# Loops on boundaries of 256 instructions, and a second node block that is always summed, in a two-layer graph network

**Profile.** The page is one execution under the profiler, slowest core; times in us unless marked ns, Lnnn a source line. Parts: engine busy times, 40 slices in busy tenths (PEclk is TensorE's granted clock), DMA queues, the critical chain, the costliest instruction groups (busy, mean ns, idle before and its releaser), DMA issues.

```text
span 4822.0 us, 70463 instructions
## 1 busy us (share of the span) xinstructions
PE 3531.0 (73%) x18552; PEld 2949.6 (61%) x18553; DVE 2594.1 (54%) x3877; ACT 1001.2 (21%) x1570; POOL 2408.3 (50%) x2363
## 2 busy tenths in 40 slices
PE   6999999999999489656666665765555655656554
PEld 2899999999999478545445554554444444444443
DVE  3789898898888777545555322223223333333223
ACT  2445454445444434200000000001000000000000
POOL 0555555565555000355555565555554555555554
PEclk9999999999999799878888888887788888888777
DMA  2666666666666055434443543333222222222222
GB/s 100 183 177 182 175 180 175 178 176 174 178 174 175 23 174 210 154 111 127 118 120 117 125 129 114 118 114 93 77 72 65 70 64 66 73 74 75 67 75 89
DMA packets 325571, 595.29 MB, mean 123 GB/s; under 512 B 76984, under 2 KB 196136, under 8 KB 325416
## 3 DMA queue, kind: packets, MB, share of 16 engines
q0 software_dynamic: 137984, 411.19, 30.3%
q1 hardware_dynamic: 187432, 182.29, 11.4%
HBM read 477.86 MB, written 115.41 MB: 123 GB/s over the span
## 4 chain that ended last, share of the span: by engine, by line
PE 48%; another core or an unknown queue 16%; issue 15%; DVE 11%; DVEq 6%; ACT 2%; DMA 1%; SPq 0%; POOL 0%; ACTq 0%; POOLq 0%
PE pa L599 21%; PE pc L590 8%; PE pg L675 3%; PE pu L675 3%; PE pu L576 3%; PE pg L565 3%; PE pu L572 2%; DVE onehot L850 2%; DVEq L243 2%; PE pc L675 1%; DVE key L999 1%; PE pc L585 1%; DVE tops L996 1%; DVE acc L873 1%
## 5 line engine op out<-in xcount | busy, mean ns | idle before, releaser
L397 POOL DMA_INDIRECT fa<-proj,gslot x1568 | 1561.0, 996 | 1661.1 <-DVE gslot L1044 1183.1
L599 PE MATMUL pa<-fa,onehot 128*128 128x258 f32 x4776 | 1367.8, 442 | 1110.5 <-DVE acc L873 462.5
L599 PEld LDWEIGHTS pa<-fa,onehot 128*128 128x128 f32 x4776 | 1022.0, 221 | 1431.7 <-issue 719.5
L379 POOL DMA_INDIRECT fa<-ptab,slot x784 | 842.9, 1075 | 711.9 <-issue 341.5
L882 DVE TENSOR_TENSOR acc<-acc,pa 128x258 f32 x392 | 165.8, 423 | 941.8 <-remote 493.1
L590 PEld LDWEIGHTS pc<-ws,hr 128*128 128x128 f32 x4704 | 617.9, 188 | 20.6 <-issue 2.5
L590 PE MATMUL pc<-ws,hr 128*128 128x256 f32 x4704 | 627.6, 282 | 1.8 <-issue 1.8
L873 DVE TENSOR_TENSOR acc<-acc,pa 128x258 f32 x205 | 86.9, 424 | 556.0 <-remote 282.7
L850 DVE SCALAR_TENSOR_TENSOR onehot<-iota,base,src_f 128x512 f32<-128x512 f32 x377 | 268.2, 749 | 77.7 <-issue 72.5
L435 ACT ACTIVATE hr<-pu 128x512 fp32r<-128x512 f32 x392 | 212.9, 595 | 356.6 <-remote 213.9
L837 DVE SCALAR_TENSOR_TENSOR hr<-pu,hr 128x1024 fp32r<-128x1024 f32 x196 | 239.4, 1221 | 75.4 <-ACT hr L435 75.0
(11 more groups left out here) (129 smaller groups left out, 3605.5 us busy)
## 6 DMA issues: line engine op xcount, KB each, us to landing
proj<-fa SPq DMA_DIRECT2D x400, 256.0 KB
fa<-in_ea_t SPq DMA_DIRECT2D x392, 128.0 KB
fa<-proj,gslot POOLq DMA_INDIRECT x1568
fa<-ptab,slot POOLq DMA_INDIRECT x784
fa<-in_Wrel SPq DMA_DIRECT2D x32, 256.0 KB
ptab<-fa SPq DMA_DIRECT2D x25, 256.0 KB, 2.0
res<-in_x SPq DMA_DIRECT2D x1, 3072.0 KB, 14.8
out<-res SPq DMA_DIRECT2D x4, 768.0 KB
```

Source lines behind the costliest of these rows:

```text
L379: pool.indirect_dma_start(pbuf[:, n % 2, j, :], None, ptab[:, :], bass.IndirectOffsetOnAxis(ap=slot[:, n, j:j + 1], axis=0)).then_inc(s_ga ...
L397: pool.indirect_dma_start(gbuf[:, n, j, 0:H], None, proj[k - 1][:, :], bass.IndirectOffsetOnAxis(ap=gslot[:, n, j:j + 1], axis=0)).then_in ...
L599: last = nc.tensor.matmul(pa[:, bank, 0:width], keys[:, at, j, :], rows[:, j, :], start=(n == 0), stop=(n == len(todo) - 1))
```

**Starting point.**

| | before |
|---|---|
| time, median of 3 runs (lowest to highest) | 4798.91 us (4786.8 to 4803.03) |
| profiled execution, its own time | 4824.11 us |
| its span in the profile | 4822.0 us |
| busy: TensorE, VectorE, GpSimd, ScalarE | 73%, 54%, 50%, 21% |
| mean granted clock of TensorE | 0.882 |

**Task.**

```python
# first layer, h = relu(layernorm(x))
ei = concat([h[src], edge_attr])
msg = sigmoid(ei @ Wg + bg) * (relu(ei @ W1 + b1) @ W2 + b2)
x = x + layernorm(segment_sum(msg, dst) + h) * gamma + beta
# second layer, h = relu(layernorm(x))
proj = einsum('ni,rio->rno', h, W)                  # Wf forward, Wb backward
m = proj[etypes, src] + bias                        # backward: proj[etypes, dst]
m_forward = segment_sum(m * norm[:, None], dst)     # backward: summed by src
x = x + 2 * (h @ loop_weight) + self_bias + m_forward + m_backward
```

**Modification.** Eight loops of the source are placed with their start on a boundary of 256 instructions (`quads` serves GpSimd in all three stages and TensorE in the backward gather); the forward gather's loops on TensorE and VectorE are not among them. In the backward gather (k = 2) every supertile has at least two blocks in its window: `windows(1)` caps the first block at NB - 2 and raises the last to the first plus one. So the second block's sum, its keys and its addition lose their condition; a third block keeps one. At the end of a gather stage VectorE also waits for its last further addition.

```diff
+        def loop(eng, first, end):
+            eng.addr_align(256)
+            return eng.Fori(first, end)
...
         def quads(eng):
...
-            with eng.Fori(1, ST // GS) as i:
+            with loop(eng, 1, ST // GS) as i:
...
             def sum_further(k, par, rows, width, w):
                 lo, hi, wx = w
-                with pe.If(hi > lo):
-                    with pe.Fori(lo + 1, hi + 1) as b:
-                        pe.wait_ge(s_xadd[k], wx + b)
-                        pe.wait_ge(s_xoh[k], wx + b)
-                        products(k, 1 - par, 2, rows, width).then_inc(s_xagg[k], 1)
+                def sum_block(b):
+                    pe.wait_ge(s_xadd[k], wx + b)
+                    pe.wait_ge(s_xoh[k], wx + b)
+                    products(k, 1 - par, 2, rows, width).then_inc(s_xagg[k], 1)
+                if k == 2:
+                    sum_block(lo + 1)
+                with pe.If(hi > lo + (k == 2)):
+                    with pe.Fori(lo + 1 + (k == 2), hi + 1) as b:
+                        sum_block(b)
...
             def windows(k):
...
+                if k == 1:
+                    link(nc.vector.tensor_scalar(first_neg, first_neg, float(2 - NB), None, ALU.max))
+                    link(nc.vector.tensor_scalar(extra, first_neg, -1.0, 1.0, ALU.mult, ALU.add))
+                    link(nc.vector.tensor_tensor(last, last, extra, ALU.max))
...
             def add_sums(k, s, par, keys, width, w):
...
+                if k == 2:
+                    compare_next()
+                    add_own_block()
+                    add_rest()
+                else:
+                    with dve.If(hi > lo):
+                        compare_next()
+                    add_own_block()
+                    with dve.If(hi > lo):
+                        add_rest()
...
-                    with dve.Fori(1, ST // GS) as i:
+                    with loop(dve, 1, ST // GS) as i:
...
-                add_sums(k, ST - 1, 1, keys, AW, windows_of(dve, k - 1, ST - 1, 1)[0])
+                w = windows_of(dve, k - 1, ST - 1, 1)[0]
+                add_sums(k, ST - 1, 1, keys, AW, w)
+                dve.wait_ge(s_xadd[k], w[2] + w[1] + 1)
                 dve.wait_ge(s_add[k], ST)
```

More of the change, by code:

```diff
@@ L469, in _ @@
             l0_quad(0, first=True)
-            with act.Fori(1, ST // GS - 1) as r:
+            with loop(act, 1, ST // GS - 1) as r:
                 l0_quad(r)
@@ L508, in _ @@
             relations(0, True, every=True)
-            with act.Fori(1, NQ // 4) as i:
+            with loop(act, 1, NQ // 4) as i:
                 relations(i, True, every=True)
-            with act.Fori(NQ // 4, NQ // 2 - 1) as i:
+            with loop(act, NQ // 4, NQ // 2 - 1) as i:
                 relations(i, True)
@@ L647, in _ @@
             l0_pair(1, first=True)
-            with pe.Fori(2, ST // 2) as i:
+            with loop(pe, 2, ST // 2) as i:
                 l0_pair(i)
@@ L873, in add_block, with add_own_block, compare_next, add_rest @@
                     nc.vector.tensor_tensor(t, t, pa[:, 1 - par, 0:width], ALU.add).then_inc(s_xadd[k], 1)
-                with dve.If(hi > lo):
-                    compare(k, 2, bounded(dve, lo + 1), s, keys).then_inc(s_xoh[k], 1)
[L877 to L883, removed]
+                def add_own_block():
+                    dve.wait_ge(s_xadd[k], wx + lo + 1)
+                    if past(s, 1):
+                        dve.wait_ge(s_add[k], s)
+                    dve.wait_ge(s_agg[k], s + 1)
+                    t = acc[:, bass.ds(lo, 1), 0:width].rearrange("p o f -> p (o f)")
+                    nc.vector.tensor_tensor(t, t, pa[:, par, 0:width], ALU.add).then_inc(s_add[k], 1)
+                def compare_next():
+                    compare(k, 2, bounded(dve, lo + 1), s, keys).then_inc(s_xoh[k], 1)
+                def add_rest():
                     with dve.If(hi > lo + 1):
@@ L946, in _ @@
             l0_pair(1, first=True)
-            with dve.Fori(2, ST // 2 - 1) as i:
+            with loop(dve, 2, ST // 2 - 1) as i:
                 l0_pair(i)
@@ L1033, in _ @@
             forward_relations(0)
-            with dve.Fori(1, NQ // 4) as i:
+            with loop(dve, 1, NQ // 4) as i:
                 forward_relations(i)
```

**Effect.** Run time went up by 1.9%.

| | before | after |
|---|---|---|
| time, median of 8 runs (lowest to highest) | 4800.97 us (4786.8 to 4811.56) | 4891.48 us (4877.25 to 4902.94) |
| ratio, 95% interval | | 1.0188 [1.0168, 1.0209] |
| profiled execution: own time, span | 4824.11, 4822.0 us | 4880.48, 4878.7 us |
| further sums in the backward gather | 181 | 210 |
| its first to last addition of a first block | 1431.5 us | 1476.6 us |

What follows compares the result with a forecast made beforehand. The prediction took VectorE's code-loading stops in the backward gather's serial sums as the removable loss, with GpSimd's gathers as the floor. 4799 - 400 + 30 was given as about 4440 us; it predicted 4450 us, range 4330 to 4740.

Steps and rivals of the forecast that it cites:

- the reading of the stop: Backward gather: VectorE's 9.5 us stop each round is code loading; placed, it vanishes or shrinks, recovering most of 461.8 us.
- the sum: Whole kernel: 4799 - 400 + 30, given as about 4440 us.
- the sum's floor of 20 us a round: Backward gather: sixteen gathers on GpSimd take 20.0 us a round, so the round falls from 30.7 only to 21 or 23.
- The conditionals: VectorE's backward gather loop: with its place fixed and conditionals gone, the stop should vanish or shrink; no separate size given.
- The added sums: Backward gather: 16 to perhaps 50 one-block supertiles sum two, about 1.4 us each, up to 70 us, partly hidden.
- the first stage: First stage, TensorE busy 1371 of 1460 us: gains next to nothing.
- strongest other way: Backward gather: stop only moves to another instruction of the round, extra sums come on top, 4850 us; slower given 0.11.

**Why the prediction was wrong.**

The forecast was 4450 us; 4891.48 us was measured, slower instead of faster.

**What fell is the reading of the stop.** The prediction saw VectorE stand for 9.5 us in each round of four supertiles, at one fixed instruction, with no engine named as the cause, and took it for loading of VectorE's code; placed and shortened, the loop was to lose most of 461.8 us of such waits. They stayed: 459.0 us after, in the same place of the round. Three measurements speak against code. The transfers of the kind "instruction" number two in 1400 us of that stage before and none after. With the loops placed and nothing else changed the kernel took 4856.43 us, about 51 us more than before. And the changed kernel with a quarter of GpSimd's indirect gathers, and every instruction of TensorE and VectorE in its place, had no remote wait left and took 4344.6 us. With all the gathers but a quarter of their bytes it took 4876.5 us, as the changed kernel does. So VectorE did not lack code in these stops: it waited for TensorE's release, which comes late while GpSimd issues its gathers. Why the release is late stays open.

That the kernel without stops lands within the forecast range (4330 to 4740 us) bears out that they are worth hundreds of microseconds, but not the sum: that kernel also lacks three quarters of the gathers, on which the sum's floor of 20 us a round rested. The sum itself was added wrongly by 11 us: 4799 - 400 + 30 is 4429, not 4440.

By the Trainium skill, "Runtime: NRT & Kernel Launch", Instruction fetch mechanics, a branch whose target is not in the two code pages at hand waits for a fetch. The rounds of this stage don't show that: VectorE's loop body is 151 instructions before the change, and no page is fetched in its rounds. The entry of the first layer's placed loop agrees with it: VectorE stands there for 13.5 us and goes on just after a packet of code.

**Better evidence was at hand.** "Remote" says only that the profile found nobody who ended a wait; it doesn't say that the engine lacked code. The DMA view has the instruction queues in lines of their own, for any stretch, and they rule the reading out. The trace's own semaphore records also tell what VectorE waited for: TensorE's sum of the second block ends at 4035.28 us in the round that the prediction looked at, but its release is recorded at 4045.36 us, 2.3 us after the last gather of the run left GpSimd (4042.11 + 0.95). VectorE's addition starts 0.2 us behind the release, at 4045.56 us: nothing of its own holds it up.

**The conditionals.** The prediction counted them with the placing. An undisturbed supertile of two blocks takes 4.45 us with and without them, since VectorE decides its branches while TensorE still multiplies.

**The added sums were sized well.** 16 to 50 supertiles were expected to gain a block at 1.4 us each, up to 70 us, partly hidden, and 30 us went into the sum. There are 29 (210 further sums for 181), an estimated 1.7 us each undisturbed. In the traces the supertiles that gained a block take 2.7 us more each, 76 us in all, with the whole change and with this part alone; the rest of the stage gave part of it back. With this part alone the median was 37 us higher (ratio 1.0076 [1.0048, 1.0104]).

**The price of the placing was left out.** The prediction let the first stage gain next to nothing. It loses: at the entry of its loop TensorE stands for 10.6 us and VectorE for 13.5, once, and the stage takes 13.5 us more. VectorE goes on there 0.31 us after a packet of code has landed: by the trace it waits for code where the change placed a loop, and not where the prediction looked. The prediction's strongest other way (the stop stays, moved to another instruction, the sums come on top, 4850 us) was right in its sign and its second part; the stop did not move, and the price of the placing was missing.

**The main cause, then:** the change removes no wait on the path, and pays twice. Placing the loops alone costs about 51 us (ratio 1.0102 [1.006, 1.0144]) and always summing the second block alone about 37 us; together 88 of the 91 us measured. Of the 51 us, the gap at the first layer's entry is shown: with only the first layer's three loops placed the kernel took 4833.9 us, 30 us more, and its trace has the first layer 18.7 us longer. With only the other five loops placed the loss was 18 us (ratio 1.0037 [1.0012, 1.0061]). Some 30 to 40 us of the placing are thus outside that gap, and where they go isn't settled. The kernels with placed loops load 159 to 168 packets of code in their traces, the two without 155 and 156; what the packets other than those of the first layer's entry cost wasn't measured.

**What to carry to other kernels.**

Before a repeated stop is put down to code, look whether the instruction queues move anything in that stretch; a loop that stays loaded has nothing to gain from being placed, and entering it at a new place can cost some ten microseconds, while its code is loaded. A branch on an engine that waits for another is free, so making its work unconditional only adds that work, here to a serial chain. And a round whose stops go away with a quarter of the gathers asks for fewer or otherwise spread gathers, not for shorter code; no run here tried either with the right sums.

**What the runs showed of the hardware.**

TensorE's release can come far behind its last matmul. In the rounds of the backward gather it came 0.01 to 0.02 us after the matmul's recorded end where GpSimd's run of indirect DMAs had just begun, and mostly about 10 us after, in places 11, where some eight to ten of a run of sixteen had been issued back to back. The timeline after, GpSimd and TensorE in the round shown above:

```profile
4060.14 3.75 PE L604 MATMUL pa<-fa,onehot 128*128 128x258 f32 x16 [0.70 <-DVE acc L888]
...
4070.72 0.94 POOL L402 DMA_INDIRECT fa<-proj,gslot  x1 [0.30 <-issue]
4074.26 0.42 DVE L888 TENSOR_TENSOR acc<-acc,pa 128x258 f32 x1 [9.49 <-remote]
...
4074.73 3.81 PE L604 MATMUL pa<-fa,onehot 128*128 128x258 f32 x8 [10.84 <-DVE acc L888]
```

The products end at 4063.89 us and VectorE goes on 2.6 us after the run's last gather. The effect doesn't depend on the bytes (69 or 17 GB/s) and is gone with a quarter of the DMAs; what holds the release back wasn't found, and the matmuls' ends are modelled, so it may be the matmul itself that is late. The stops cost clock as well: after ten idle microseconds TensorE's eight matmuls take 3.81 us at a granted clock of 0.50, the 1.2 GHz level, where sixteen took 3.75 at 1.00, the full 2.4 GHz; over 3400 to 4300 us the granted clock is 0.85 with the stops and 1.00 without them.
